# Attention and ternary feed-forward layer: search units between the halves of the last key products, and another order of the weight pieces

**Profile.** One profiled execution on the slowest core, in us unless ns is written; L12 is line 12 of the kernel. 1 busy time (PEld: TensorE's weight loads), 2 busy tenths in 40 slices (PEclk: granted clock), 3 DMA queues, 4 the chain that ended last, 5 costly groups with the idle time before them and its releaser, 6 DMA issues.

```text
span 312.0 us, 7431 instructions; the slowest of 8 cores (306.1 to 312.0 us)
## 1 busy us (share of the span) xinstructions
PE 284.3 (91%) x2349; PEld 164.9 (53%) x2349; DVE 232.3 (74%) x355; ACT 206.3 (66%) x407; POOL 116.9 (37%) x152
## 2 busy tenths in 40 slices
PE   3876999999977999998999999988999999898984
PEld 3732655535454554554555554544555554556974
DVE  1789987887786557898899998887889852581455
ACT  1168796333455447998989989877988868564061
POOL 8234550300000024888585581785268600200000
PEclk9999999999998558999999999999999999999999
DMA  5980356416697700000000002001000000000001
GB/s 129 328 284 34 83 161 169 97 34 145 176 196 139 151 1 3 9 28 4 19 18 21 2 3 67 4 3 41 28 4 0 2 3 2 2 2 2 1 34 36
DMA packets 13413, 19.24 MB, mean 62 GB/s; under 512 B 1920, under 2 KB 6848, under 8 KB 13376
## 3 DMA queue, kind: packets, MB, share of 16 engines
q1 hardware_dynamic: 13088, 18.69, 23.0%
q10 hardware_dynamic: 288, 0.08, 0.2%
HBM read 14.05 MB, written 4.46 MB: 59 GB/s over the span
## 4 chain that ended last, share of the span: by engine, by line
PE 58%; DVE 10%; issue 7%; DMA 6%; ACT 6%; POOL 5%; SPq 5%; DVEq 0%; POOLq 0%; ACTq 0%
PE bank L646 17%; PE bank L627 11%; PE wide L567 7%; PE bank L508 4%; DVE maxes L985 3%; ACT ring L1320 3%; DMA k_parts<-k_split 3%; DVE stats L903 2%; SPq L1685 2%; DMA gate_all<-gate 2%; DMA own<-x_own 2%; PE bank L532 2%; PE bank L519 2%; PE wide L609 1%; PE bank L609 1%
## 5 line engine op out<-in xcount | busy, mean ns | idle before, releaser
L985 DVE TENSOR_REDUCE maxes<-wide 128x2 f32<-128x1024 f32 x128 | 155.2, 1225 | 28.5 <-PE wide L567 27.2
L1320 ACT ACTIVATE ring<-bank 128x512 f32<-128x512 f32 x231 | 125.4, 598 | 32.4 <-PE bank L627 21.0
L567 PE MATMUL wide<-keys,queries 50*128 50x512 f32 x256 | 92.3, 468 | 0.0
L627 PE MATMUL bank<-queries,keys 50*128 50x256 f32 x432 | 84.1, 315 | 4.5 <-DVE maxes L985 2.7
L646 PE MATMUL bank<-ring,values 128*17 128x256 f32 x1008 | 82.2, 399 | 1.9 <-ACT oT L1326 0.7
L627 PEld LDWEIGHTS bank<-queries,keys 50*128 50x128 f32 x432 | 57.0, 195 | 46.9 <-issue 46.6
L567 PEld LDWEIGHTS wide<-keys,queries 50*128 50x128 f32 x256 | 45.0, 191 | 8.7 <-issue 8.7
L1493 POOL TENSOR_TENSOR rstd<-meanvar,half 128x4 f32<-128x4 f32 (+1 forms) x11 | 10.8, 978 | 54.2 <-DVE meanvar L911 54.2
L646 PEld LDWEIGHTS bank<-ring,values 128*17 128x17 f32 x1008 | 17.2, 96 | 20.4 <-issue 7.5
L1590 POOL MEMSET u_turned<- 128x1024 f32 x1 | 1.0, 956 | 51.7 <-PE bank L670 51.7
L1506 POOL TENSOR_TENSOR rden<-oT,inverse 128x8 f32<-128x8 f32 x7 | 11.6, 1661 | 22.1 <-ACT oT L1351 21.5
(11 more groups left out here) (192 smaller groups left out, 366.9 us busy)
## 6 DMA issues: line engine op xcount, KB each, us to landing
x_early<-x SPq DMA_DIRECT2D x4, 512.0 KB, 11.2
x_late<-x SPq DMA_DIRECT2D x4, 512.0 KB, 13.2
k_parts<-k_split SPq DMA_DIRECT2D x8, 256.0 KB, 3.9
keys<-k_parts SPq DMA_DIRECT2D x16, 128.0 KB, 4.1
keys<-k_parts SPq DMA_DIRECT2D x8, 256.0 KB, 5.3
k_parts<-k_split SPq DMA_DIRECT2D x8, 128.0 KB, 5.1
prep<-w_fc SPq DMA_DIRECT2D x8, 128.0 KB, 2.0
prep<-w_proj SPq DMA_DIRECT2D x2, 512.0 KB, 3.5
```

What stands on the lines that cost most here:

```text
L567: ins = e.matmul(wide[n % 2][:, half_rows * BANK:(half_rows + 1) * BANK], queries[rows, q // QT, hp, q % QT * P:(q % QT + 1) * P], keys[ro ...
L627: ins = e.matmul(bank[:, i * nq * P:(i + 1) * nq * P], keys[rows, hp, kt * P:(kt + 1) * P], queries[rows, q0 // QT, hp, :])
L985: e.tensor_reduce(maxes[:, BLOCKS[b][0], q, 2 * gp:2 * gp + 2, at], wide[n % 2][:, :].rearrange("p (j n) -> p j n", j=2), AX_X, ALU.max) \
L1320: e.activation(probs[n % RING], banks[USE["s", n][0]], ACT.Exp).then_inc(s_exp, 1)
```

**Timings so far.**

- time, three runs: 313.53, 315.05, 335.33 us
- time of the profiled execution: 313.49 us
- its span on the slowest core (6): 312.0 us
- spans of cores 0 to 7: 306.8, 306.8, 309.8, 309.7, 308.8, 306.1, 312.0, 311.1 us
- granted clock of cores 0 to 7: 0.982, 0.989, 0.965, 0.982, 0.966, 0.989, 0.966, 0.966
- busy: TensorE, VectorE, ScalarE, GpSimd: 91%, 74%, 66%, 37%
- row maxima of the search on VectorE: 128 of 1225 ns, 155.2 us
- exponentials on ScalarE: 256 of about 600 ns

**Computes.**

```python
def attn(x, q_w, q_b, k_w, k_b, v_w, v_b, conv_w, conv_b, out_w, out_b):   # x (1, 4096, 256), 16 heads of 16
    q = x @ q_w.T + q_b
    xd = depthwise_conv(x, conv_w, stride=2, padding=1) + conv_b            # 2048 tokens
    k, v = xd @ k_w.T + k_b, xd @ v_w.T + v_b
    att = softmax(einsum('bhnd,bhmd->bhnm', q, k) * scale)
    return einsum('bhnm,bhmd->bhnd', att, v) @ out_w.T + out_b

def bitlinear(x, w):
    scale = clip(mean(abs(w), axis=1, keepdims=True), 1e-05, None)
    return x @ (clip(round(w / scale), -1, 1) * scale).T

def ffn(x, fast_b, w_fc, w_proj, u, v, gate):                               # 256 -> 1024 -> 256, rank 16
    h = bitlinear(x, w_fc) + gate * (x @ v.T @ fast_b.T @ u.T)
    r = maximum(h, 0)
    return bitlinear(r * r, w_proj)

x = x + attn(layernorm(x), ...)
x = x + ffn(layernorm(x), ...)
```

**Change tried.** The plan of the weight pieces is new: the value-bias product moves from step 3 to 45, the low-rank product from 5 to 39, the sizes of the first layer start at step 4 rather than 7, the last piece is at 51 rather than 55. The clearing of the low-rank tiles becomes a piece of its own, at step 18. The first three loads of w_fc go out with the first size (step 4) rather than with the value bias (step 3). The key products of the last slice are issued in two halves (one contraction half each) with a search unit after each half, and step 0 itself has no search between its scores.

```diff
@@ -333,12 +333,12 @@
-        WORK = ((3, "value_bias", 0), (5, "low", 0), (7, "size", 0), (9, "size", 1), (11, "w1", 0), (12, "size", 2),
-                (13, "w1", 1), (15, "size", 3), (17, "w1", 2), (19, "size", 4), (20, "w1", 3), (21, "size", 5),
-                (23, "w1", 4), (24, "size", 6), (27, "w1", 5), (28, "size", 7), (29, "w1", 6), (31, "w1", 7),
-                (32, "u", 0), (33, "half_size", 0), (35, "half_size", 1), (39, "w2", 0), (41, "w2", 1),
-                (43, "half_size", 2), (44, "ut", 0), (45, "half_size", 3), (47, "ut", 1), (49, "scale", 0),
-                (51, "w2", 2), (55, "w2", 3))
+        WORK = ((4, "size", 0), (5, "size", 1), (7, "w1", 0), (9, "size", 2), (11, "w1", 1), (12, "size", 3),
+                (15, "w1", 2), (17, "size", 4), (18, "zeros", 0), (19, "w1", 3), (20, "size", 5), (21, "size", 6),
+                (23, "w1", 4), (25, "size", 7), (27, "w1", 5), (28, "w1", 6), (29, "w1", 7), (30, "u", 0),
+                (31, "half_size", 0), (33, "half_size", 1), (35, "ut", 0), (36, "ut", 1), (37, "w2", 0),
+                (39, "low", 0), (41, "w2", 1), (43, "half_size", 2), (44, "half_size", 3), (45, "value_bias", 0),
+                (47, "scale", 0), (49, "w2", 2), (51, "w2", 3))
@@ -509,16 +509,17 @@ (TensorE)
-            def other_keys(s, t):
+            def other_keys(s, t, half=None):
                 first, end, _, _ = TILES[t]
-                i, bank = lend(("rk", s, t))
+                i, bank = lend(("rk", s, t)) if half in (None, 0) else (USE["rk", s, t][0], banks[USE["rk", s, t][0]])
                 if s == 0 and t == 0:
                     e.wait_ge(s_const_k, 16)
-                for k in range(KC):
+                for k in range(KC) if half is None else (half,):
                     convolved(s, k)
                     ins = e.matmul(bank[0:end - first, :], kw[:, k, first:end], xd[:, s, k, :], start=(k == 0),
                                    stop=(k == KC - 1))
-                ins.then_inc(s_filled[i], 1)
+                    if k == KC - 1:
+                        ins.then_inc(s_filled[i], 1)
@@ -838,18 +839,21 @@
             place_max(0)
-            other_keys(3, 0)
+            for k in range(KC):
+                other_keys(3, 0, k)
+                done = max_scores(done, done + 2)
             for step, (b, j) in enumerate(STEP):
                 at, end = (2 * goal[step] if step else done), 2 * goal[step + 1]
                 for gp in range(GP):
-                    if at < end:
+                    if at < end and step:
                         score_and_search(step, gp, at)
                         at += 2
                     else:
                         score_pair(step, gp)
                     if step == 0 and gp == 0:
-                        other_keys(3, 1)
-                        at = max_scores(at, at + 2)
+                        for k in range(KC):
+                            other_keys(3, 1, k)
+                            at = max_scores(at, at + 2)
                         values_of(7)
@@ -1182,12 +1186,14 @@ (VectorE)
-            reduce_max(16, 19)
+            reduce_max(16, 20)
             lower_keys(3, 0)
-            reduce_max(19, 20)
+            reduce_max(20, 21)
             lower_keys(3, 1)
+            reduce_max(21, 22)
             for step, (b, j) in enumerate(STEP):
-                reduce_max(goal[step], goal[step + 1])
+                if step:
+                    reduce_max(goal[step], goal[step + 1])
@@ -1583,12 +1589,19 @@ (GpSimd)
             def weights(what, n):
                 if what == "low":
-
-                    j, k = USE["low",]
-                    e.wait_ge(s_filled[j], k + 1)
+                    split_low()
+                elif what == "zeros":
+
+                    for s in range(2):
+                        e.wait_ge(s_kout[s], STORES * 16)
                     for zeros in (u_turned, *y3):
                         e.memset(zeros[:, :].bitcast(F32), 0.0).then_inc(s_low_zero, 1)
-                    split_low()
+                elif what == "value_bias":
+                    i, k = USE["vo",]
+                    e.wait_ge(s_emptied[i], k + 1)
+                    e.wait_ge(s_own_norm, TT)
+                    e.tensor_tensor(own[:, :, :], own[:, :, :], ob_all[:, :].unsqueeze(1).broadcast_to([P, TT, C]),
+                                    ALU.add).then_inc(s_biased, 1)
@@ -1634,13 +1647,6 @@
-                if step == BEGIN[1]:
-
-                    i, k = USE["vo",]
-                    e.wait_ge(s_emptied[i], k + 1)
-                    e.wait_ge(s_own_norm, TT)
-                    e.tensor_tensor(own[:, :, :], own[:, :, :], ob_all[:, :].unsqueeze(1).broadcast_to([P, TT, C]),
-                                    ALU.add).then_inc(s_biased, 1)
@@ -1724,7 +1730,7 @@ (SyncE)
             def weights(what, n):
-                if what == "value_bias":
+                if (what, n) == ("size", 0):
                     for f in range(AHEAD):
                         load_fc(f)
```

**Effect.** Slower: a run takes 1.3% more time than it did.

The changed kernel takes 317.87 us in the median (314.94 to 319.79), the kernel before 314.66 us beside it. The ratio is 1.013, with a 95% interval of 1.009 to 1.017: it is slower, by more than the measurement is uncertain and by less than 2%. The profiled execution of the changed kernel took 314.94 us, with a span of 313.4 us on core 4, its slowest; it is the shortest of the 14.

A forecast was written before the change was run, and what follows sets the result against it. Row maxima on VectorE were taken to pace the kernel from about 88 us, ScalarE and TensorE almost even. On the slowest core +1 - 4 + 4 - 1 gave about 0, so 314.0 us, range 307.0 to 319.5.

The forecast's parts named there:

- the mechanism: Steps 3 to 5: the value-bias wait goes, but ScalarE's first size at step 4 stands about 8 us for weight rows.
- the wait of the value-bias product: Step 3: its 2.00 us wait for the late loads, with the low clock until about 120 us, is taken away.
- the landing: First weight rows before step 4's size: issued at 100.63 us behind the key placement, taking 7.7 us, landing near 108.
- TensorE's restart: Second half of step 5: TensorE stops until about 109 us, some 1 us behind the kernel before on this core.
- the low clock: Slowest core, from step 3 until about 120 us: after 109, five half steps at full clock win 4 us.
- The sum: Whole kernel, made on the slowest core: +1 - 4 + 4 - 1, about 0.
- strongest way to slower: After the stop: low clock lasts 20 us and further size pieces wait for their rows, 322 us; slower given 0.16.
- the microsecond of the later plan: Second-layer pieces: the denser plan later should win about 1 us.
- the clock after the stop: Behind the long stop: the low clock should come again, and ten us of it would take 4 us back.
- the search between the key halves: Last key products: lets VectorE start about 1 us earlier, which the stop swallows.

**Why the prediction was wrong.**

The prediction was 314.0 us and "about the same"; the kernel takes 317.87 us, 1.3% slower than before. The time is in the range of 307.0 to 319.5, the direction was missed.

**The cause of the slowdown.** The change moves ScalarE's first size from step 7 to step 4, while the w_fc rows that it reads are loaded behind the placement of the last key slice, as before. ScalarE waits for them 4.9 to 9.9 us on every core (7.1 in the mean), and TensorE and VectorE stop behind it. With those three loads alone put ahead in the queue, the same kernel took 305.26 us, ratio 0.966 to the kernel before instead of 1.013. No wait for the rows and no low clock between 60 and 140 us were left, and step 10 of 64, whose end ScalarE's copy of the divisors marks, came 9.7 us earlier in the mean of the eight cores. That takes back more than the whole slowdown.

**Right: the mechanism.** The prediction said that the wait of the value-bias product for its late loads goes and that a longer one comes at the first size, because nothing issues the loads sooner. It put the landing near 108 us, and the first size starts at 108.2 us in the mean. It put TensorE's restart near 109; the mean is 109.4 (105.9 to 112.7). The Trainium skill, page "DMA: Bandwidth & Descriptors", section "Queues, rings and completion order", says that each DMA engine consumes its descriptors in the order of the ring. The trace is in line with it: the three loads behind the key placement land after 8.1, 6.9 and 6.5 us on core 4 of the changed kernel, its five later ones after 2.0 to 3.3 us.

**Wrong: the low clock, and one core for eight.** The sum was made on the core that was slowest in one execution before. There the low clock had run from 99.5 to 119.9 us. The prediction exchanged these 20 us for ten at the low clock behind the stop: 4 us won, 4 us lost, beside 1 us of delay. In the two profiled executions the latest core fits that, 1.0 us behind at step 10; the mean, 1.9 us behind, and the earliest, 2.4, do not:

| step 10 reached, us | earliest core | mean | latest core |
|---|---|---|---|
| before | 122.6 | 125.3 | 128.5 |
| changed, with the rows loaded early (no stop) | 116.1 | 117.5 | 119.7 |
| changed | 125.0 | 127.2 | 129.5 |

Without the stop the change is worth 7.8 us in the mean (8.8 between the latest cores, 6.5 between the earliest); the stop costs 9.7 us in the mean and meets every core. The prediction did say that cores which had kept their clock would fall further behind, but no number for it went into the sum.

The difference of these two executions, 1.9 us at step 10 and 1.45 us in the time, is still less than that of the medians, 3.2 us, because the profiled execution of the changed kernel is the shortest of its 14. The spans and granted clocks of 12 executions of the changed kernel, and of 10 of the kernel before from beside the experiments, show the rest:

| | before | changed |
|---|---|---|
| span of the fastest core, mean, us | 304.7 | 309.3 |
| mean of the eight cores, us | 308.8 | 312.5 |
| span of the slowest core, mean, us | 313.1 | 316.1 |
| granted clock of the slowest core, mean | 0.967 | 0.961 |
| the same in the profiled execution | 0.966 | 0.973 |

An estimate from these clocks: time at 0.50 is twice the missing share of the span, so the slowest core spent about 21 us at the low clock before and 25 us in the changed kernel (17 in its profiled execution). In the profiled execution some 4 us of the low clock, in the mean, fell into the stop and cost nothing. So by this estimate the slowest core's low clock did not get shorter by ten us; it stayed about as long, and the stop came on top. Where it fell in the executions without a trace is not on record. That a late restart and a long low clock can meet on one core is: with the whole key products under the new plan, one core stood until 111.9 us, kept the low clock until 133.5, and the execution took 320.80 us. The prediction had a low clock of 20 us behind the stop as its strongest way to slower, at 322 us.

**Not counted: the work that moves.** The kernel before with value bias and low rank moved late, and nothing else, reaches step 10 at 120.2 us instead of 125.3. The prediction set only the wait and its clock against the stop, but the four cores whose value-bias product waited at most 0.5 us gained 3.4 to 5.7 us as well: the two products left the stretch (1.13 and 0.64 us of TensorE on core 1), and with them a wait of 1.06 us behind the low rank. These gains stood in no term, so the costs were underrated by more than the total shows. Of the other 2.7 us down to 117.5 some 0.6 go with the key halves; the rest was not taken apart.

**Wrong: the microsecond of the later plan.** The denser plan was to win about 1 us at the pieces of the second layer. From step 10 to the last step the kernel before takes 157.0 us and the changed one 157.2 us in the mean. The block of steps 35 to 42 is 0.6 us shorter (23.4 against 24.0), the next one 0.8 to 1.0 us longer (23.8 to 24.1 against 23.0 to 23.1).

**Half right: the clock after the stop.** Ten us at the low clock were to take 4 us back. The clock does fall, to 0.50 on every core. But part of it falls into the stop, when nothing runs. TensorE works at the low clock for 6.9 us in the mean afterwards (3.9 to 15.7). Without the stop the first size starts 7.0 us earlier and step 10 comes 9.7 us earlier, so the low clock took about 2.7 us in the mean of this execution, not 4. The Trainium skill, page "TensorE: Matmul & The Clock Gate", section "Loop structure matters more than you think", has a matmul stream that waits for a DMA drop to the low rate, which this trace shows. The full rate came back by 120 us on seven of eight cores.

**Right, but hiding a gain: the search between the key halves.** The prediction gave it 1 us, swallowed by the stop. It was swallowed: with the last key products issued whole again, under the new plan, the time is 319.03 us, the same within the measurement. Without the stop it is worth about 1.9 us (305.26 with halves, 307.11 whole), though the intervals touch. The clock goes with it: with whole products it falls between 88 and 100 us on five of eight cores, with halves on none.

**What to carry to other kernels.**

When a consumer moves to an earlier step, look up when its data lands, and move the load with it: the place of the load in the queue is part of the plan. A stop on the engine that frees the buffers stops every engine behind it within one or two buffers. And when the time is that of the slowest of several cores, do not make the sum on the one core that was slowest in one execution: here its low clock was the largest loss to win back, while the new stop cost 9.7 us in the mean and met all eight, each with a low clock of its own behind it.

**What the runs showed of the hardware that was not expected.**

Short gaps were followed by the low clock. In step 0, in the kernels with whole key products (before, and three of the runs), TensorE waits 1.35 us for VectorE between 87 and 92 us on each of the 32 traced cores, and on 23 of them the granted clock falls to 0.50 at 89 to 94 us, for 3 to 14 us. In the three kernels with the halves TensorE has no wait over 0.66 us between 84 and 100 us, and the clock falls there on none of 24 cores. That the length of the gap decides it, and not the rest of the other order, is not shown. A gap of 1.22 to 1.96 us in the run with the sizes late was followed by the low clock on five cores, not on three, and one of 1.73 us was among those three.

How long the low clock lasts does not follow the gap. In the kernel before, a gap of 2.00 us was followed by 20 us at 0.50 on one core, with TensorE busy throughout, and a gap of 3.24 us by 7 us on another. The stop of 9.78 us had 10 us of it in all, the stops of 7.19 and 8.75 us on two other cores 20 and 27 us. Why some gaps bring the low clock and others not, and what sets its length, is not settled by these runs.
